# Attention layers of a graph network: of a layer's first gathers, those behind the first group wait, at every second pair, until the rows asked for have landed

## The diff under test

Of the first 17 pairs of a layer, pairs 7, 9, 11, 13 and 15 now wait until all rows asked for so far in the group of the pair before (`b`) have landed. Pair 7 waits for the 14 tiles of group 0, pairs 9, 11 and 13 for the first 4, 8 and 12 tiles of group 1, and pair 15 for the first 2 tiles of group 2. Each gather adds 16 to its semaphore.

```diff
@@ -1177,6 +1177,9 @@
                     g, k = divmod(i, PG)
                     if i >= AHEAD:
                         eng.wait_ge(s.agg, i - AHEAD + 1)
+                    elif i >= PG and (i - PG) % 2 == 0:
+                        b = (i - 1) // PG
+                        eng.wait_ge(g_in[b % RG], 16 * 2 * (i - b * PG))
                     for t in range(2 * k, 2 * k + 2):
                         c = g * GM + t
                         gather(eng, K.tables[l][0:K.rows + P * C, :], K.src_row[:, c:c + 1], G[:, g % RG, t, :], g_in[g % RG])
```

## What the kernel has to compute

```python
src = jnp.concatenate([edge_index[0], loop])
dst = jnp.concatenate([edge_index[1], loop])
h = x
for l in range(5):
    xw = h @ W[l]
    xj = xw[src].reshape(-1, H, D) + edge_emb.reshape(-1, H, D)
    xi = xw[dst].reshape(-1, H, D)
    alpha = leaky_relu(einsum(xi, att_i) + einsum(xj, att_j), 0.2)
    ea = exp(alpha - segment_max(alpha, dst)[dst])
    alpha = ea / (segment_sum(ea, dst)[dst] + EPS)
    h = segment_sum(xj * alpha[..., None], dst).mean(axis=1) + b
    if l < 4:
        h = relu(h)
```

## Where the time went without the edit

| | before |
| --- | --- |
| time, median of 3 (lowest to highest) | 5603.57 us (5603.47 to 5604.43) |
| profiled execution: its time, its span | 5609.2 us, 5607.5 us |
| PE busy | 4551.4 us (81%) |
| DVE busy | 4329.5 us (77%) |
| ACT busy | 3444.6 us (61%) |
| POOL busy | 3217.1 us (57%) |
| gathers into `gat_G` (L777) | 980, 1049.4 us, 1071 ns each |

### One profiled run, no edit

How to read it: one execution, slowest core, us unless ns; L and a number is a source line. 1 busy time by engine, 2 the same in 40 slices (tenths; PEclk the granted TensorE clock), 3 DMA queues, 4 the chain that set the end, 5 groups by cost and what they waited for, 6 DMA issues and landing times. The chain is left out here.

```text
span 5607.5 us, 103069 instructions
## 1 busy us (share of the span) xinstructions
PE 4551.4 (81%) x28203; PEld 3918.0 (70%) x28203; DVE 4329.5 (77%) x16158; ACT 3444.6 (61%) x9440; POOL 3217.1 (57%) x3003
## 2 busy tenths in 40 slices
PE   4899999999959969969979789776986758778565
PEld 3777777877749968868868678545765647656465
DVE  4699999999967768868778788785766759757765
ACT  1788887877738858857767577544762337656400
POOL 0778887876676546456366366124642357565267
PEclk6999999999979989989989899756997879989855
DMA  2899886665536636546456455587753449755332
GB/s 73 173 213 228 222 218 215 223 212 186 186 118 138 140 91 138 121 100 139 100 121 138 95 134 140 137 249 194 153 112 108 139 122 249 212 107 116 59 98 85
DMA packets 1111725, 841.45 MB, mean 150 GB/s; under 512 B 210587, under 2 KB 1063679, under 8 KB 1110833
## 3 DMA queue, kind: packets, MB, share of 16 engines
q1 hardware_dynamic: 1030852, 706.29, 47.9%
q0 software_dynamic: 77040, 128.08, 10.7%
q10 hardware_dynamic: 3264, 0.50, 0.1%
HBM read 390.83 MB, written 448.11 MB: 150 GB/s over the span
## 5 line engine op out<-in xcount | busy, mean ns | idle before, releaser
L777 POOL DMA_INDIRECT gat_G<-table,k_src_row x980 | 1049.4, 1071 | 521.6 <-PE gat_psE L1595 306.8
L1355 DVE SCALAR_TENSOR_TENSOR gat_Gw<-gat_own,gat_al,gat_Gw 128x128 f32<-128x128 f32 x1960 | 552.1, 337 | 179.0 <-ACT gat_Gw L1488 179.0
L1594 PE MATMUL gat_psG<-gat_ends_at,gat_Gw 128*128 128x128 f32 x3920 | 620.8, 282 | 21.6 <-DVE gat_Gw L1355 20.3
L1488 ACT ACTIVATE gat_Gw<-gat_G,gat_al 128x128 f32<-128x128 f32 x1960 | 612.0, 404 | 23.6 <-DVE gat_al L1330 23.6
L1594 PEld LDWEIGHTS gat_psG<-gat_ends_at,gat_Gw 128*128 128x128 f32 x3920 | 526.5, 195 | 34.0 <-issue 17.7
L1606 PE MATMUL gat_psZ<-gat_aggT,t_gat_wh 128*128 128x256 f32 x1960 | 513.0, 385 | 2.7 <-ACT gat_hT L1503 1.3
L467 POOL TENSOR_TENSOR nodes_rstd<-nodes_var,k_half 128x14 f32<-128x14 f32 x138 | 361.0, 2616 | 196.6 <-DVE nodes_var L533 195.6
L1496 ACT ACTIVATE gat_aggT<-gat_psG 128x512 f32<-128x512 f32 x490 | 292.6, 597 | 239.1 <-PE gat_psE L1595 220.8
L1595 PE MATMUL gat_psE<-gat_ends_at,gat_wex 128*128 128x128 f32 x1960 | 383.9, 278 | 0.0
L1606 PEld LDWEIGHTS gat_psZ<-gat_aggT,t_gat_wh 128*128 128x128 f32 x1960 | 336.9, 192 | 34.9 <-issue 5.7
L1503 ACT ACTIVATE gat_hT<-gat_psZ,t_gat_bias 128x256 f32<-128x256 f32 x490 | 234.2, 478 | 122.1 <-PE gat_psZ L1607 117.7
(11 more groups left out here) (667 smaller groups left out, 14050.9 us busy)
## 6 DMA issues: line engine op xcount, KB each, us to landing
table<-nodes_rows SPq DMA_DIRECT2D x660, 198.0 KB
table<-nodes_n SPq DMA_DIRECT2D x396, 192.0 KB
gat_own<-table SPq DMA_DIRECT2D x490, 132.0 KB
table<-gat_rows SPq DMA_DIRECT2D x392, 132.0 KB
nodes_x<-in_x SPq DMA_DIRECT2D x132, 192.0 KB
out<-nodes_x_out SPq DMA_DIRECT2D x132, 192.0 KB
gat_ex<-in_ex_pad SPq DMA_DIRECT2D x70, 336.0 KB
gat_G<-table,k_src_row POOLq DMA_INDIRECT x980
```

The lines of the kernel that those rows point to most:

```text
L777: eng.indirect_dma_start(to, None, table, bass.IndirectOffsetOnAxis(ap=index, axis=0)).then_inc(sem, 16)
L1355: ins = eng.scalar_tensor_tensor(Gw[:, i % RS, t, h, :], own[:, i % RO, t, 0:D], al[:, g % 2, 1, a:a + 1], Gw[:, i % RS, t, h, :], ALU.mul ...
L1488: ins = eng.activation(Gw[:, i % RS, t, h, :], G[:, g % RG, 2 * k + t, 0:D], ACT.Copy, scale=al[:, g % 2, 0, a:a + 1])
L1594: eng.matmul(o[:, h * P:(h + 1) * P], Gw[:, i % RS, t, h, :], ends_at[:, i % RS, t, :], start=True, stop=True)
```

## Expected

The prediction took the gathers at each layer's head as the bound: four waits of about 1.6 us, 32 us in five layers, plus 2 us for clock, on 5603.6 us gave 5637.6 us; forecast 5637 us, range 5624 to 5650 us.

## On the chip

Run time went up by 0.51%.

The kernel became 0.5% slower: 5639.33 us against 5609.68 us for the kernel before, medians of 12 runs each. The ratio is 1.0051, with a 95% interval of 1.0037 to 1.0066, which is 21 to 37 us on the time before.

The account below looks back on a forecast made before the run.

Parts of the forecast that it names:

- What bounds a layer's head: Head of each attention layer: gathers hold up the kernel; TensorE idles, 3.73 us in layer 1, until VectorE has group 1's scores.
- the pace of the tiles: Gathers at a layer's head: tiles land as fast as they are asked for, one in about 1.25 us.
- The main cause: Pairs 7, 9, 11 and 13, ahead of group 1's last gather: four waits delay TensorE 6.4 us a layer, 32 us in five.
- The price of a wait: GpSimd, from a gather's end to its landing: about 1.6 us a wait; 1.3 us or up to 1.74 us were the bounds.
- The fifth wait at nothing: The wait that acts on group 2, whose rows were not waited for before: given no cost.
- 2 us for TensorE's clock: TensorE behind its longer idle time: the clock may be lower, adding 2 us to the kernel.
- Nothing comes back later in the layer: Rest of each layer: little is regained, as TensorE is busy 94.51 of 100 us and all three compute engines start equally late.
- The strongest objection: Later in a layer: idle time of 5.5 us in every 100 swallows the late start, about 5606 us; chance of the same 0.06.

## Looking back

### Why the prediction was right

The forecast was 5637 us with 5624 to 5650 us as the range; the kernel took 5639.33 us against 5609.68 us for the kernel before on the same occasions, 0.51% slower (0.37 to 0.66%), where 0.6% was forecast. The medians differ by 29.7 us, and the sum of the forecast had 34 us, on a start of 5603.6 us that was 6 us lower; part of the closeness of 5637 to 5639 is luck, as these two offset each other.

**What bounds a layer's head: right.** The forecast said that TensorE stands idle until the scores of group 1 are there, and that these follow the last gather of that group. Before, TensorE stopped for 3.73 us in layer 1, and the scores started 1.60 us after that gather. With the change it stopped for 9.31 us, and the scores started 1.65 us after it. The forecast put the pace of the tiles at one in about 1.25 us; between the last gathers of groups 0 and 1 of that layer it was 18.62 / 14 = 1.33 us. No term of the sum used it.

**The main cause: four waits a layer ahead of the last gather of group 1.** Each of them holds GpSimd until the rows it has asked for have landed. The asking for group 1 ends later by that, and TensorE, which already stood idle for the scores of these rows, stands idle for longer. GpSimd's asking for the rows of groups 0 and 1 came 29.5 us late over five layers in the trace, and TensorE came 29.6 us late to the end of its stop, of the 38.0 us by which the layers grew. TensorE's waits for scores at such turns grew from 17.3 us to 49.4 us. With the four waits at pairs 7, 9, 11 and 13 alone the kernel took 5635.28 us against 5605.22 us, ratio 1.0051, the whole cost of the change. With a wait at each of the seven pairs 7 to 13 it took 5662.01 us against 5605.22 us, the stop was 73.2 us, and both the asking and TensorE were 54.5 us late.

**The price of a wait: right in kind, and about a tenth too high.** The forecast took 1.6 us a wait from the time between the end of a gather and the start of what needs it, 6.4 us a layer. The 25 waits took 50.8 us, 2.03 us each. The 20 of them ahead of the last gather of group 1 took 33.6 us beyond the 0.30 us that lies between two gathers anyway, 1.68 us each. The time by which the asking came late is less, 29.5 us or 1.47 us a wait, because the gathers between the waits kept GpSimd busy for 4.0 us less. The forecast had no term for that; with seven waits a layer it was 3.2 us less, and why was not tested. So the layer's head came 5.9 us late, where 6.4 us was forecast. The Trainium skill, "DMA: Bandwidth & Descriptors", section "Anatomy of one DMA — SWDGE (gpsimd) path", puts a fixed 2.0 us on such a DMA, most of it the receipt for the last byte. By this an estimate for the 67.6 kB of one gather is 2.16 us from start to landing; the trace has 2.54 us from the start of the last gather of group 1 (2059.88 us) to the scores (2062.42 us), 0.94 us of which is GpSimd's own part. The trace is 0.38 us above the page's estimate, and the measurement decides. By the page only 0.16 us of its 2.16 us go with the bytes; no run here varied them.

**The fifth wait at nothing: right as far as the timed runs can tell.** With the wait at pair 15 alone the kernel took 5604.88 us against 5605.22 us, ratio 0.9997 (0.9987 to 1.0006). It stands behind the last gather of group 1, and the rows of group 2 were there in time: before, VectorE did not wait for them at all. It is not quite free in the traces: alone it made VectorE wait 3.5 us for group 2 over five layers, and the layers were 4.0 us longer than before; with all five waits they were 4.3 us longer than with four. The timed interval ends at +3 us.

**2 us for TensorE's clock: the size came out, the reason is not shown.** In the 12 us behind the stop the granted clock, in units of full speed, averaged 0.846 before and 0.80 with the change, about 2.8 us over five layers. The forecast laid this to the longer idle time. But with the fifth wait alone, where the stop stayed at 19.4 us in all, the average was 0.826; with the four waits of a 48.8 us stop it was 0.824, and with the seven of a 73.2 us stop 0.80. Nor did it fall in every layer of the change: in layer 1 it rose from 0.76 to 0.83, in the other four it fell by 0.06 to 0.09. So 1 to 3 us of clock is what these single traces show, without a tie to the length of the stop.

**Nothing comes back later in the layer: right.** The strongest objection was that a layer's later idle time swallows the late start, which would have left about 5606 us. Between the start of the layer and the turn of group 1's scores the five layers had grown by 29.6 us in the traces, and at their last aggregations by 37.5 us; nothing was given back, and some was added. Of what was added, the clock has about 2.8 us and the waits of TensorE for VectorE's weighted rows 4.1 us. The forecast had no term for the latter. They do not follow the number of waits on GpSimd, as with seven a layer they were only 1.3 us above before; why they grew was not tested.

**TensorE's order is not the cause.** One can hold that the cost arises because TensorE asks for the scores of group 1 behind pair 1, five pairs before it uses them. With that turn moved behind pair 3 the kernel without the waits took 5597.39 us and with them 5646.23 us, against 5609.10 us for the kernel before. So the waits cost 49 us there by the medians, 34 to 60 us with the intervals, and made the layers 40.1 us longer in the traces (38.0 us without the move): not less than without it. Why the timed cost was higher than the 30 us without the move is open. VectorE stops for the same rows in its own order, behind its pair 3, and needs the turned scores one pair later; the rows of group 2 are late as well. VectorE's order was not moved in any run, so what part it has is not shown.

### What to carry to other kernels

A gather that waits for the one before it to land costs that one's latency each time, here 1.7 us on the issuing engine, and nearly all of it is paid where the rows are already waited for. Before putting a wait into a stream of requests, look at how many of the requests behind it belong to data for which an engine stands idle: ahead of the last such request each wait cost 1.5 to 1.6 us of the kernel's time, behind it none that the timed runs could resolve. An idle engine tells where lateness shows first, not what causes it: with its wait moved further back the idle time turned up in other waits.

### What the runs showed of the hardware

A gather of 128 rows of 528 bytes took GpSimd 0.94 us or a little more to ask for, 1.00 us on average over the first 28 of layer 1, and its rows were in use about 1.6 us after that: 1.60 us at the end of group 1 in layer 1 with 28 gathers asked for without a pause, 1.65 us with a wait for all rows at every second pair.

A wait for all rows asked for held GpSimd a little longer than that: 1.80 to 2.20 us from the end of one gather to the start of the next at pairs 7 to 13 of layer 1, and 3.25 us at pair 15.

The gathers between such waits kept GpSimd busy for less time: 139.6 us for the 140 first gathers of five layers without waits, 135.6 us with four waits a layer among them, and 136.4 us with seven.

TensorE's granted clock behind a stop did not simply follow the length of the stop. In layer 1 it was 0.76 in the 12 us behind a stop of 3.73 us and 0.83 behind one of 9.31 us; in layer 4 it was 0.88 behind 3.60 us and 0.79 behind 9.24 us.
